# A hybrid block on one Trainium2 chip: image 0's chain two slots earlier, image 1's variance to statistics and most of image 0's values behind the first five pairs

## The chip, the cores and the metric

One Trainium2 chip, all 8 cores. Each core runs the same program on 2 of the 16 images. The time is that of the slowest core on the device, in microseconds (us); the kernel before took 374.9 us (median of 3 runs, 374.61 to 375.38).

## The reference

Input x is 16 x 96 x 32 x 32. Two residual blocks follow each other:

```python
x = x + L0(gn(x))   # conv 3x3 of x and of its two mirror images, 96 -> 32 channels each; per direction:
                    # layer norm, Mamba (in_proj, depthwise taps of 4, silu, softplus(dt), scan over
                    # 1024 positions with 64 x 16 states, gate by silu(z), out_proj) + skip * xn;
                    # the three joined to 96 channels, layer norm, proj
x = x + L1(gn(x))   # qkv; three branches of 2 heads of 16: neighbourhood attention with windows
                    # 3, 5, 7 and dilations 1, 2, 3, softmax(q k + bias) v; proj
```

gn is a group norm over groups of 3 channels and all positions; each block needs the statistics of the whole image before it starts.

## The kernel before, in words

A core has 2 images (I = 0, 1) of three directions each, so 6 units (U = 3 I + direction). The scan of a unit is cut into 8 tiles of 128 rows (8 channels x 16 states) by 1024 positions; T = 8 U + t numbers the 48 tiles, and one tile is one slot of the plan. The attention of an image has 25 pairs, a pair being a block of queries with its keys for two heads.

The work of each engine is an in-order list of items, written by `schedule()`. `put` appends items at once to all engines' lists; `at(slot, items, lag)` sets items aside that `finish(slot)` appends at the end of that slot, on TensorE in the slot itself, on the other engines `lag` slots later (1 if nothing is said). An engine passes over items of which it has no part. Waits on semaphores follow from the items. So moving an item in the tables moves all its instructions on all engines, and whatever stands behind it in an engine's list waits with it.

Per scan tile T: `decay` (TensorE spreads dt over the 128 rows into psum, L1076; ScalarE takes the exponential there, L1214 with a_col), `input` (TensorE spreads dt x, L1056; VectorE multiplies by B, L1579), `scan` (VectorE, L1586; GpSimd multiplies the states by C, L1735, but VectorE itself for the last tile, L1590), `sum` (TensorE adds the 16 states of two tiles, L1093, five slots behind). At a unit's end `gate` (VectorE, L1597) multiplies by silu(z). TensorE's list holds one decay, one input and every other slot a group of sums per slot; what else stands in a slot (`front` items, which write one of two psum banks in turn) comes behind the input of the next tile.

Image I's chain from its units to the attention: `out` (TensorE L1104, VectorE L1603), `center` (L1109, squared by ScalarE), `var2` (L1113, ScalarE: logarithm and exponential), `proj` (L1116, VectorE L1610, then added to x on GpSimd and VectorE, L750), `astats`, `agmean`, `agvar`, `ascale` (group norm: VectorE L1439 to L1442 and small operations, TensorE L1120 and L1124), `order` (ScalarE and GpSimd L772 write the normed image in the order of each branch), `qk` (f = 1 the keys, one matmul L1132 per half; f = 0 the queries, three matmuls L1135 per half), then three bf16 parts of queries and keys: `ahi` (ScalarE), `arest` (keys on VectorE L784, queries on GpSimd), `amid` (ScalarE), `alo` (keys on VectorE L788, queries on GpSimd). `qk_load` copies the parts into the layout of the scores, 12 loads of 192 KB on SyncE's queue per image. The keys' rest is kept in `sq`, in which `center` writes its square too:

```python
elif name == "center":
    I, h = item[1:]
    need(act, x1_ready, 2 * I)
    need(act, a_lo_done[1], I)
    A(sq[:, columns(h)], front[0:C, :], ACT.Square).then_inc(act_read, 1)
```

`values` are the value products (TensorE, L1144, 32 columns each), 25 steps per image in groups of 4; `value` copies a branch's values to sbuf (ScalarE). The first scores wait for all 12 loads:

```python
if p == 0:
    pe.wait_ge(qk_loaded, 16 * QK_LOADS * (I + 1))
```

A pair is `score` (TensorE L1160), `pair` (VectorE L1630: bias and maximum; ScalarE: exponential and sum), `shares` (VectorE L1637: reciprocal; GpSimd L1762: product), four pairs later `transpose` (TensorE L1178) and `copy` (VectorE L742 or ScalarE), and every third pair `pv` (TensorE L1201). Image 0's first `pv` is due at pair 8. GpSimd and VectorE are kept off each other by hand in some slots: `after_dve()` lists scan tiles whose product by C waits until a named operation of VectorE is done.

## Time and profile before

| | us |
|---|---|
| median of 3 runs (lowest, highest) | 374.9 (374.61, 375.38) |
| the profiled execution | 374.52 |
| its span on the slowest core, core 6 | 372.7 |
| spans of the eight cores | 366.1 to 372.7 |
| TensorE, matmuls, busy on core 6 | 294.8 (79%) |
| VectorE | 282.9 (76%) |
| ScalarE | 212.5 (57%) |
| GpSimd | 195.4 (52%) |

The span runs from the first to the last instruction of a core; the execution's own time is that of all cores with what lies around them. Busy shares are means over stages with different limits: the stage up to about 262 us is the scans, the rest attention. An f32 matmul stands as two records in the trace. The granted clock is that of TensorE, 1.00 for 2.4 GHz and 0.50 for 1.2 GHz.

### The profile page before, as it was taken

The page shows a single profiled execution, that of the slowest core. Times are in us where ns is not written, and L with a number is a line of the kernel's source. Part 1 is how long each engine was busy: PE and PEld are TensorE (multiplying, and loading weights), DVE is VectorE, ACT ScalarE, POOL GpSimd, SP SyncE. Part 2 cuts the span into 40 slices and gives each one's busy share as a digit, 9 for nine tenths or more (in the row PEclk, how much of TensorE's full clock was granted, in tenths as well). Part 3 has the DMA queues.
Part 4 walks back from the last instruction along what each step waited for, and adds up shares of the span by engine and source line. Part 5 has one row for each costly group of instructions (what it writes and reads, how often), then busy time and mean ns, then how long its engine had stood idle before and what let it go on. Part 6 is the DMA issues. An engine that isn't in the chain of part 4 may idle for free.

```text
span 372.7 us, 4774 instructions; the slowest of 8 cores (366.1 to 372.7 us)
## 1 busy us (share of the span) xinstructions
PE 294.8 (79%) x1494; PEld 122.6 (33%) x1494; DVE 282.9 (76%) x525; ACT 212.5 (57%) x450; POOL 195.4 (52%) x182
## 2 busy tenths in 40 slices
PE   0799999967666776675877697498889989998884
PEld 0533223312110110110121131112257757965652
DVE  3423267885799989999999999998725576787883
ACT  1121486457666584675465474184442898986681
POOL 2200003575368866984865586696421755663560
PEclk9999999997885898988788879659965599996999
DMA  7759531653044704420340062002591029800001
GB/s 190 161 49 84 114 49 44 159 139 86 0 59 91 170 5 78 120 70 14 95 105 0 15 144 55 0 1 47 73 121 14 0 38 124 100 3 20 25 3 42
DMA packets 16251, 25.22 MB, mean 68 GB/s; under 512 B 3006, under 2 KB 10384, under 8 KB 16226
## 3 DMA queue, kind: packets, MB, share of 16 engines
q1 hardware_dynamic: 16082, 24.52, 35.6%
q10 hardware_dynamic: 144, 0.39, 0.4%
q8 instruction: 12, 0.20, 0.2%
q14 instruction: 13, 0.11, 0.1%
HBM read 11.92 MB, written 3.57 MB: 42 GB/s over the span
## 4 chain that ended last, share of the span: by engine, by line
PE 46%; DVE 27%; issue 17%; ACT 5%; POOL 2%; DMA 2%; ACTq 0%; DVEq 0%
DVE hs L1586 11%; PE psum L979 9%; DVE hs L1579 6%; PE psum L1144 4%; PE psum L1178 3%; PE psum L1135 3%; PE psum L1201 3%; PE psum L1093 2%; PE psum L1076 2%; PE psum L1002 2%; DMA xin<-in_x 2%; PE psum L1160 2%; DVE stack L1630 2%; PE psum L1056 2%; PE psum L924 2%
## 5 line engine op out<-in xcount | busy, mean ns | idle before, releaser
L1735 POOL TENSOR_TENSOR hs<-hs,arena 128x1024 f32<-128x1024 f32 x47 | 111.3, 2369 | 60.4 <-DVE hs L1586 21.5
L1586 DVE TENSOR_TENSOR_SCAN hs<-psum,hs 128x1024 f32<-128x1024 f32 x48 | 109.3, 2277 | 1.9 <-ACT psum L1214 1.9
L1214 ACT ACTIVATE psum<-psum,a_col 128x1024 f32<-128x1024 f32 x48 | 51.9, 1083 | 62.6 <-PE psum L1076 58.6
L1579 DVE TENSOR_TENSOR hs<-psum,arena 128x1024 f32<-128x1024 f32 x48 | 58.1, 1211 | 13.0 <-PE psum L1056 8.8
L1762 POOL TENSOR_TENSOR stack<-stack,rden 128x384 f32<-128x384 f32 (+4 forms) x50 | 34.8, 698 | 36.9 <-DVE rden L1637 36.8
L1076 PE MATMUL psum<-stack,pick_dt 96*128 96x512 bf16 x90 | 33.3, 458 | 22.6 <-DVE hs L1586 22.6
L1214 ACT ACTIVATE stack<-stack,mx 128x192 f32<-128x192 f32 (+4 forms) x100 | 41.2, 414 | 9.2 <-DVE mx L1630 9.1
L1056 PE MATMUL psum<-stack,pick_dt 96*128 96x512 bf16 x90 | 32.9, 454 | 13.3 <-DVE hs L1579 13.2
L979 PE MATMUL psum<-early 96*96 96x512 f32 x72 | 36.2, 646 | 1.9 <-DVE early L1501 1.9
L1093 PE MATMUL psum<-hs,consts 128*32 128x512 f32 x192 | 32.4, 756 | 0.1
L1630 DVE CUSTOM_DVE_ANT_0 stack<-psum,bias 128x192 f32<-128x192 f32 (+4 forms) x100 | 27.2, 308 | 5.6 <-PE psum L1160 5.3
L1178 PE MATMUL psum<-consts,stack 128*96 128x128 f32 (+4 forms) x164 | 27.9, 287 | 1.7 <-POOL stack L1762 0.7
L742 DVE COPY xz<-psum 96x512 f32<-96x512 f32 (+1 forms) x32 | 21.7, 680 | 6.8 <-PE psum L1178 6.6
L1076 PEld LDWEIGHTS psum<-stack,pick_dt 96*128 96x128 bf16 x90 | 7.3, 108 | 56.9 <-DVE hs L1586 37.7
L797 POOL TENSOR_TENSOR hs<-hs,part 128x512 f32<-128x512 f32 x1 | 1.2, 1156 | 44.3 <-ACT part L1214 44.3
L1056 PEld LDWEIGHTS psum<-stack,pick_dt 96*128 96x128 bf16 x90 | 6.6, 103 | 50.5 <-DVE hs L1579 29.4
L1144 PEld LDWEIGHTS psum<-wts,early 96*80 96x80 f32 (+4 forms) x164 | 20.0, 208 | 3.9 <-issue 3.2
L1144 PE MATMUL psum<-wts,early 96*80 96x32 f32 (+4 forms) x164 | 20.2, 283 | 0.1
L1178 PEld LDWEIGHTS psum<-consts,stack 128*96 128x96 f32 (+4 forms) x164 | 18.8, 138 | 3.9 <-issue 1.9
L979 PEld LDWEIGHTS psum<-early 96*96 96x96 f32 x72 | 11.8, 175 | 22.4 <-issue 20.4
L1214 ACT ACTIVATION_READ_ACCUMULATOR stack<-stack,mx 128x1 f32 (+3 forms) x100 | 18.9, 189 | 0.0
L1214 ACT ACTIVATE part<-arena 128x512 bf16<-128x512 f32 x20 | 12.1, 623 | 10.9 <-DVE arena L1557 8.4
(184 smaller groups left out, 487.7 us busy)
## 6 DMA issues: line engine op xcount, KB each, us to landing
arena<-bc_scratch SPq DMA_DIRECT2D x10, 512.0 KB
stack<-part SPq DMA_DIRECT2D x24, 192.0 KB, 3.0
qk_st<-parts SPq DMA_DIRECT2D x12, 192.0 KB, 6.2
hs<-parts SPq DMA_DIRECT2D x12, 192.0 KB, 6.6
xn<-xseq SPq DMA_DIRECT2D x4, 512.0 KB, 6.7
xin<-in_x SPq DMA_DIRECT2D x2, 384.0 KB, 7.2
out<-xin SPq DMA_DIRECT2D x4, 192.0 KB, 2.1
plane_scratch<-plane_scratch SPq DMA_DIRECT2D x2, 332.8 KB
```

The source lines that it names most:

```text
L979: i = nc.tensor.matmul(conv_ps[I][h][0:C, :], conv_w[:, tap, :], xpad[:, I, y0 + h * H // 2:y0 + (h + 1) * H // 2, x0:x0 + W], start=tap = ...
L1056: i = nc.tensor.matmul(dx_ps[:, columns(h)], pick_dt[:, t // 2, :], stack[:, v, 1, 2 * h + t % 2, :], start=True, stop=True)
L1076: i = nc.tensor.matmul(dt_ps[T % 2][:, columns(h)], pick_dt[:, t // 2, :], stack[:, U % 2, 0, 2 * h + t % 2, :], start=True, stop=True)
L1093: i = nc.tensor.matmul(y_ps[o:o + CB, :], sum_states[:, m, :], hs[:, (U * TILES + 2 * m + g) % RING, columns(h)], start=m == 0, stop=m == ...
L1144: m = nc.tensor.matmul(front[0:nk, index * CB:(index + 1) * CB], positions(xg[:, br, :], br, i, c), v_w[:, br, :], start=True, stop=True)
L1178: m = nc.tensor.transpose(pt_ps[0:nk, bank(I, p), o:o + nq], sc[0:nq, ring(I, p), h, at:at + nk], ident[0:nq, 0:nq])
L1214: return nc.scalar.activation(out, in_, func, **k)
L1579: tt(hs[:, T % RING, :], dx_ps, bc[:, v, 0, :], ALU.mult).then_inc(u_done, 1)
L1586: nc.vector.tensor_tensor_scan(state, dt_ps[T % 2], state, 0.0, ALU.mult, ALU.add).then_inc(scan_done, 1)
L1630: nc.vector.tensor_tensor_reduce(sc[0:nq, r, h, 0:nk], s_ps[0:nq, bank(I, p), h * SEG:h * SEG + nk], bias(br, i, h), -1.0, 3e38, ALU.add, ...
L1735: tt(state, state, bc[:, v, 1, :], ALU.mult).then_inc(hc_done, 1)
L1762: tt(e, e, rden[0:nq, r, :].rearrange("p (h o) -> p h o", o=1).to_broadcast([nq, HEADS, nk]), ALU.mult).then_inc(norm_done, 1)
```

## The change

Only tables of order change; no operation is added, dropped or resized.

- Unit 5: `in_z` from slot 27 to 24, `in_x` and the tables around it from 29 to 28, `dt` and the exponentials behind it from 31 to 30.
- Image 0: `out` from slots 32 and 34 to 29 and 31, and all behind it two slots earlier (center's first half three): statistics at 38, `qk` at 42 to 45. `ahi` and the loads of the hi parts, `arest`, `amid` and the keys' `alo`, of which most stood behind the last tile, now stand in slots 44 to 47.
- `after_dve()`: the two held products on GpSimd are those of tiles 37 and 38, not 39 and 40.
- Image 1: `var2`, `proj` and `astats` leave the stretch between the last tile and pair 0 for pairs 0, 1 and 2; its group norm, `order` and `qk` follow one or two pairs later than before.
- Image 0's values: one group stays ahead of pair 0 and six stand at pairs 0 to 5, where four groups stood ahead of pair 0 and three at pairs 0 to 2.

```diff
@@ -202,13 +202,13 @@
         first = TILES * (n - 2)
         base = max(first + TILES, 0)
         if n > 1:
-            x_at = first + 5 - (n == 2)
-            at(first + 3 + 3 * (n == 3), ("in_z", n))
+            x_at = first + 5 - (n in (2, 5))
+            at(first + 3 + 3 * (n == 3) - 3 * (n == 5), ("in_z", n))
 
             at(x_at + 1, ("silu_table",), *(("silu_z", U) for U in ((0, 1), (2,), (3, 4), (5,))[n - 2]), lag=0)
             at(x_at, ("in_x", n))
             at(x_at + 1, ("ln_table",), lag=0)
-            at(base - 1, ("dt", n), ("sp_exp", n), ("sp_log", n))
+            at(base - 1 - (n == 5), ("dt", n), ("sp_exp", n), ("sp_log", n))
             at(base + 1, ("bc", n), ("bc_store", n))
         if n > 2:
             at((8, 12, 18)[n - 3], ("xn4", n), lag=0)
@@ -242,21 +242,24 @@
     def slot(U, t):
         return TILES * U + t
 
-    for t, h in ((0, 0), (2, 1)):
-        at(slot(4, t), ("out", 0, h))
-    for t, name, h in ((3, "center", 0), (4, "center", 1), (5, "var2", 0), (6, "var2", 1)):
-        at(slot(4, t), (name, 0, h), lag=0)
-    for t, h in ((6, 0), (7, 1)):
-        at(slot(4, t), ("proj", 0, h))
-    at(slot(5, 0), ("astats", 0), lag=0)
-    at(slot(5, 1), ("agmean", 0), ("zero", 0), lag=0)
-    at(slot(5, 2), ("agvar", 0), ("ascale", 0), lag=0)
-    at(slot(5, 3), ("order", 0, 0), ("order", 0, 2, 0), ("order", 0, 2, 1), lag=0)
-    at(slot(5, 4), ("order", 0, 1), ("order", 0, 2, 2), lag=0)
+    for T, h in ((29, 0), (31, 1)):
+        at(T, ("out", 0, h))
+    for T, name, h in ((32, "center", 0), (34, "center", 1), (35, "var2", 0), (36, "var2", 1)):
+        at(T, (name, 0, h), lag=0)
+    for T, h in ((36, 0), (37, 1)):
+        at(T, ("proj", 0, h))
+    at(38, ("astats", 0), lag=0)
+    at(39, ("agmean", 0), ("zero", 0), lag=0)
+    at(40, ("agvar", 0), ("ascale", 0), lag=0)
+    at(41, ("order", 0, 0), ("order", 0, 2, 0), ("order", 0, 2, 1), lag=0)
+    at(42, ("order", 0, 1), ("order", 0, 2, 2), lag=0)
     for n in range(4):
-        at(slot(5, 4 + n), ("qk", 0, 1 - n // 2, n % 2))
-    at(slot(5, 6), ("ahi", 0, 1), lag=0)
-    at(slot(5, 7), ("qk_load", 0, 1, 0), lag=0)
+        at(42 + n, ("qk", 0, 1 - n // 2, n % 2))
+    at(44, ("ahi", 0, 1), lag=0)
+    at(45, ("qk_load", 0, 1, 0), ("arest", 0, 1), lag=0)
+    at(46, ("ahi", 0, 0), ("amid", 0, 1), lag=0)
+    at(47, ("qk_load", 0, 0, 0), ("arest", 0, 0), ("amid", 0, 0), ("alo", 0, 1), lag=0)
+    at(47, ("qk_load", 0, 1, 1), lag=0)
 
 
     finish(-1)
@@ -293,25 +296,23 @@
     last = UNITS - 1
     fill = values(0, 4)
     put(("sum", last, TAPS - 2), ("sum", last, TAPS - 1),
-        ("ahi", 0, 0), ("arest", 0, 1), ("arest", 0, 0), ("amid", 0, 1), ("qk_load", 0, 0, 0), ("amid", 0, 0), ("gate", last),
-        ("out", 1, 0), ("out", 1, 1), ("alo", 0, 1), ("alo", 0, 0), ("zero", 1), *(("qk_load", 0, f, m) for m in (1, 2) for f in (1, 0)))
-    for name in ("center", "var2"):
-        put((name, 1, 0), (name, 1, 1), *fill.pop(0))
-    put(("proj", 1, 0), ("proj", 1, 1), ("astats", 1))
-    put(*fill.pop(0), *fill.pop(0))
+        ("alo", 0, 0), ("gate", last),
+        ("out", 1, 0), ("out", 1, 1), ("zero", 1), ("qk_load", 0, 0, 1), ("qk_load", 0, 1, 2), ("qk_load", 0, 0, 2))
+    put(("center", 1, 0), ("center", 1, 1), *fill.pop(0))
+    at(pair(0, 0), ("var2", 1, 0), ("var2", 1, 1), lag=0)
+    at(pair(0, 1), ("proj", 1, 0), ("proj", 1, 1))
     for n, steps in enumerate(fill):
         at(pair(0, n), *steps)
-
-
-    at(pair(0, 0), ("agmean", 1))
-    at(pair(0, 1), ("agvar", 1))
-    at(pair(0, 3), ("ascale", 1), lag=0)
+    at(pair(0, 2), ("astats", 1), lag=0)
+    at(pair(0, 2), ("agmean", 1))
+    at(pair(0, 3), ("agvar", 1))
+    at(pair(0, 4), ("ascale", 1), lag=0)
     for n, items in enumerate(([("order", 1, 0)], [("order", 1, 1)], [])):
-        at(pair(0, 3 + n), *items, ("order", 1, 2, n), lag=0)
+        at(pair(0, 5 + n), *items, ("order", 1, 2, n), lag=0)
     for n in range(4):
-        at(pair(0, 6 + 2 * n), ("qk", 1, 1 - n // 2, n % 2))
-
-    for f, first in ((1, 9), (0, 13)):
+        at(pair(0, 7 + 2 * n - n // 2), ("qk", 1, 1 - n // 2, n % 2))
+
+    for f, first in ((1, 10), (0, 13)):
         for n, name in enumerate(("ahi", "arest", "amid", "alo")):
             at(pair(0, first + n), (name, 1, f), lag=0)
     for n, f, m in ((11, 1, 0), (13, 1, 1), (14, 1, 2), (15, 0, 0), (17, 0, 1), (17, 0, 2)):
@@ -370,7 +371,7 @@
             if name and base + lag >= 0:
                 out[base + lag] = name, n
 
-    out[39], out[40] = ("x1", 0), ("gv", 0)
+    out[37], out[38] = ("x1", 0), ("gv", 0)
     return out
```

In the changed kernel all lines from the tenth on have a number higher by one. Three places show what this does to the engines' lists. A row is one instruction as it stands in the list, with its line and tiles; x says how many alike follow each other.

TensorE from the last slots to the first scores; `early` is the image in branch order (keys' and queries' products), `yg` the gated units, `ys` the output, `sq` the square. Before:

```order
L1093 MATMUL psum<-hs,consts 32x512 x4
L1135 MATMUL psum<-early,wts 96x512 x2
L1135 MATMUL psum<-early,q_turned 96x512
L1093 MATMUL psum<-hs,consts 32x512 x8
L1104 MATMUL psum<-yg,wts 32x512 x6
L1109 MATMUL psum<-ys,consts 96x512 x2
L1144 MATMUL psum<-wts,early 96x32 x8
L1113 MATMUL psum<-sq,consts 96x512 x2
L1144 MATMUL psum<-wts,early 96x32 x8
L1116 MATMUL psum<-ys,proj_w 96x512 x2
L1144 MATMUL psum<-wts,early 80x32 x16
L1160 MATMUL psum<-qk_st 128x192 x2
```

With the change:

```order
L1136 MATMUL psum<-early,wts 96x512 x2
L1136 MATMUL psum<-early,q_turned 96x512
L1077 MATMUL psum<-stack,pick_dt 128x512 x2
L1100 MATMUL psum<-xz,d_diag 128x512
L1057 MATMUL psum<-stack,pick_dt 128x512 x2
L1077 MATMUL psum<-stack,pick_dt 128x512 x2
L1094 MATMUL psum<-hs,consts 32x512 x12
L1105 MATMUL psum<-yg,wts 32x512 x6
L1110 MATMUL psum<-ys,consts 96x512 x2
L1145 MATMUL psum<-wts,early 96x32 x8
L1161 MATMUL psum<-qk_st 128x192 x2
L1161 MATMUL psum<-qk_st 128x160 x2
```

The second query product stood between the last sums; it now stands ahead of the last two tiles' decays and an input. Behind the sums, one group of values instead of four stands ahead of the first scores, and variance and projection come after them.

VectorE from the last tile's input product on. Before:

```order
L1579 TENSOR_TENSOR hs<-psum,arena 128x1024
L1586 SCALAR_TENSOR_TENSOR hs<-psum,hs 128x1024 x2
L1590 TENSOR_TENSOR hs<-hs,arena 128x1024
L784 TENSOR_TENSOR sq<-early,parts 96x1024
L1597 TENSOR_TENSOR yg<-psum,xz 128x512
L1603 SCALAR_TENSOR_TENSOR ys<-xseq,wts,psum 96x512 x2
L788 TENSOR_TENSOR parts<-sq,parts 96x1024
L1610 TENSOR_TENSOR ys<-psum,sq 96x512 x2
L750 TENSOR_TENSOR xin<-ys,xin 96x512
```

With the change, from the keys' rest on:

```order
L785 TENSOR_TENSOR sq<-early,parts 96x1024
L1580 TENSOR_TENSOR hs<-psum,arena 128x1024
L1587 SCALAR_TENSOR_TENSOR hs<-psum,hs 128x1024
L1580 TENSOR_TENSOR hs<-psum,arena 128x1024
L1587 SCALAR_TENSOR_TENSOR hs<-psum,hs 128x1024
L789 TENSOR_TENSOR parts<-sq,parts 96x1024
L1587 SCALAR_TENSOR_TENSOR hs<-psum,hs 128x1024
L1591 TENSOR_TENSOR hs<-hs,arena 128x1024
L1598 TENSOR_TENSOR yg<-psum,xz 128x512
L1604 SCALAR_TENSOR_TENSOR ys<-xseq,wts,psum 96x512 x2
L1631 ISA stack,mx<-psum,bias 128x192
```

The keys' rest and low part (`parts`) stood behind the last product and behind the output; they now stand two slots and one scan ahead of the last scan, and pair 0 follows the output directly.

ScalarE, from a half of the keys' product on (`early<-psum`, q_bias: a product read). Before:

```order
L1214 ACTIVATE psum<-psum,a_col 128x1024
L1214 ACTIVATE early<-psum,q_bias 96x512
L1214 ACTIVATE parts<-early 96x1024
L1214 ACTIVATE psum<-psum,a_col 128x1024
L1214 ACTIVATE early<-psum,q_bias 96x512 x2
L1214 ACTIVATE parts<-early 96x1024
L1214 ACTIVATE parts<-sq 96x1024
L1214 ACTIVATE parts<-rest 96x1024
```

With the change:

```order
L1215 ACTIVATE psum<-psum,a_col 128x1024
L1215 ACTIVATE early<-psum,q_bias 96x512
L1215 ACTIVATE psum<-psum,a_col 128x1024
L1215 ACTIVATE early<-psum,q_bias 96x512
L1215 ACTIVATE parts<-early 96x1024
L1215 ACTIVATE parts<-sq 96x1024
L1215 ACTIVATE psum<-psum,a_col 128x1024
L1215 ACTIVATE parts<-rest 96x1024
```

Before, one product was read between the last two exponentials; now a product, the queries' high part and the keys' middle part stand between them.

## Rows read from the trace of the kernel before

**Rows 1.** Cores: span and mean granted clock of core 0 and core 6.

```profile
core 0: 366.1 us, clock 0.886
...
core 6: 372.7 us, clock 0.872
```

**Rows 2.** Core 6 by stretches: us, busy and (instructions) per engine, clock, DMA.

```profile
232.00:236.00 4.00, 1.34 (x12) 0.44 (x4) 3.93 (x6) 0.78 (x1) 2.34 (x1) 1.00 0.00 0
236.00:253.00 17.00, 13.73 (x37) 3.40 (x38) 15.92 (x16) 9.76 (x15) 14.04 (x14) 0.50 0.00 0
273.00:298.00 25.00, 24.59 (x112) 17.65 (x112) 9.69 (x46) 13.28 (x41) 8.35 (x14) 0.52 0.33 37
298.00:325.00 27.00, 25.59 (x266) 19.19 (x266) 19.31 (x95) 24.16 (x85) 15.88 (x20) 1.00 0.73 90
```

**Rows 3.** Core 6, TensorE at the handover: start us, us, line, count, [idle before].

```profile
263.74 1.93 PE L1093 MATMUL psum<-hs,consts 128*32 128x512 f32 x16
266.57 1.92 PE L1104 MATMUL psum<-yg,wts 128*32 128x512 f32 x12 [0.90 <-DVE yg L1597]
268.57 1.93 PE L1109 MATMUL psum<-ys,consts 96*96 96x512 f32 x4
270.33 1.47 PE L1144 MATMUL psum<-wts,early 96*96 96x32 f32 x16
273.05 3.24 PE L1113 MATMUL psum<-sq,consts 96*96 96x512 f32 x4 [1.25 <-ACT sq L1214]
276.09 2.66 PE L1144 MATMUL psum<-wts,early 96*96 96x32 f32 x16
278.56 3.71 PE L1116 MATMUL psum<-ys,proj_w 96*96 96x512 f32 x4
...
286.27 0.77 PE L1160 MATMUL psum<-qk_st 96*128 96x192 bf16 x4
```

**Rows 4.** Core 0, TensorE: its last sums and its first scores.

```profile
264.47 1.92 PE L1093 MATMUL psum<-hs,consts 128*32 128x512 f32 x16
...
283.03 0.77 PE L1160 MATMUL psum<-qk_st 96*128 96x192 bf16 x4 [2.00 <-DMA qk_st<-parts]
```

**Rows 5.** Core 6, DMA queue from 266 to 281 us: packets, MB, share of 16 engines.

```profile
q1 hardware_dynamic: 1008, 1.77, 97.0%
```

**Rows 6.** Core 6, ScalarE: exponentials (a_col), a product read, parts written.

```profile
245.79 1.09 ACT L1214 ACTIVATE psum<-psum,a_col 128x1024 f32<-128x1024 f32 x1 [1.45 <-PE psum L1076]
...
254.24 1.09 ACT L1214 ACTIVATE psum<-psum,a_col 128x1024 f32<-128x1024 f32 x1 [2.47 <-PE psum L1076]
...
259.26 1.09 ACT L1214 ACTIVATE psum<-psum,a_col 128x1024 f32<-128x1024 f32 x1 [2.25 <-PE psum L1076]
...
263.85 0.68 ACT L1214 ACTIVATE early<-psum,q_bias 96x512 f32<-96x512 f32 x1 [2.91 <-PE psum L1135]
...
265.53 1.04 ACT L1214 ACTIVATE parts<-sq 96x1024 bf16<-96x1024 f32 x1
```

**Rows 7.** Core 6, VectorE from the last scan on, then GpSimd beside it.

```profile
260.38 2.29 DVE L1586 TENSOR_TENSOR_SCAN hs<-psum,hs 128x1024 f32<-128x1024 f32 x1 [0.96 <-ACT psum L1214]
262.70 1.23 DVE L1590 TENSOR_TENSOR hs<-hs,arena 128x1024 f32<-128x1024 f32 x1
263.85 1.22 DVE L784 TENSOR_TENSOR sq<-early,parts 96x1024 f32<-96x1024 f32 x1
...
269.20 3.00 DVE L788 TENSOR_TENSOR parts<-sq,parts 96x1024 bf16<-96x1024 f32 x1
...
259.50 2.35 POOL L1735 TENSOR_TENSOR hs<-hs,arena 128x1024 f32<-128x1024 f32 x1 [0.95 <-DVE hs L1586]
...
268.99 2.13 POOL L788 TENSOR_TENSOR parts<-rest,parts 96x1024 bf16<-96x1024 f32 x1 [1.17 <-ACT parts L1214]
```

**Rows 8.** Core 6, TensorE: one group of sums at half and at full clock.

```profile
249.75 1.94 PE L1093 MATMUL psum<-hs,consts 128*32 128x512 f32 x8
...
259.15 1.07 PE L1093 MATMUL psum<-hs,consts 128*32 128x512 f32 x8
```

## The prediction

> **What bounds the kernel now.** I read first the spans of all cores, then the granted clock over the span, then one stretch after the other, and last single instructions where one stage hands over to the next. The time is that of the slowest core, core 6 with a span of 372.7 us; core 0 needs 366.1 us for the same work [rows 1]. The profiled execution took 374.52 us, 1.8 us more than its span, and lies 0.4 us under the median of 374.9 us; sums below are made against 374.5 us.
>
> Up to about 262 us VectorE scans without a pause and sets the pace. Then comes the handover from the scans to the attention pairs. There TensorE is the bound: it is busy for 24.59 of the 25 us from 273 on and for 25.59 of the 27 us after that, while VectorE has work for 9.69 of the 25 [rows 2]. And over those 25 us TensorE runs at 1.2 instead of 2.4 GHz: the granted clock is 0.52, and 1.00 behind them [rows 2]. That is where core 0 is quicker: it starts its last sums 0.7 us later than core 6 and its first scores 3.2 us earlier, after waiting 2.00 us for the loads of queries and keys [rows 3, 4]. On core 6 the loads had ended by 281 us, five microseconds before its first scores at 286.27 us, so TensorE's list, not the loads, sets them [rows 3, 5].
>
> So a change of order helps only if it fills one of TensorE's gaps or keeps its clock up. The change adds and removes no work. What it brings forward, the loads and VectorE's first pairs, is not what the slow core waits for; what it moves behind the first pairs is TensorE's work, and that stays to be done before pair 6 either way.
>
> **The change part by part.**
>
> *The chain of image 0, two or three slots earlier (a slot is one scan tile, 3.3 to 4.2 us).* Output, layer norm, projection, statistics and the turning for attention go from slots 32 to 44 to slots 29 to 42. VectorE's instructions there are the same ones beside the same scans, TensorE has spare time in those slots (1.34 of 4 us busy at 232 to 236 [rows 2]): nothing. The light stretch with the clock at half, 236 to 253 us [rows 2], moves forward with it: nothing either, as VectorE is the bound there. The input products of unit 5 (one to three slots earlier) and GpSimd's two waits for VectorE's statistics (two slots earlier, with them) go the same way. SyncE's queue keeps its order.
>
> *Both query products (three f32 matmuls each) go from slots 46 and 47 to slots 44 and 45.* ScalarE's exponentials follow each other in 5.02 us when a query product stands between them (254.24 to 259.26 [rows 6]). In the order after the change two such steps stand between the exponentials of tiles 44 and 46: 245.79 + 2 x 5.02 = 255.8 us, against 254.24 before. Behind it ScalarE now reads the product, writes the queries' high part and the keys' middle part before the last exponential; these three follow each other from 263.85 to 266.57 us, 2.7 us [rows 6]. So 256.9 + 2.7 = 259.6, against 259.26. That is under half a microsecond, if the products run at 2.4 GHz.
>
> *The keys' rest and low part go on VectorE between the scans.* They took 1.22 us and 3.00 us [rows 7]. The second one ran beside GpSimd's product of 2.13 us, which had started 0.21 us ahead and ended at 271.12; 1.08 us later VectorE's was done. So VectorE had stood still while GpSimd worked, and the operation itself costs 1.1 us. Before, both were spent where VectorE had time. Now the rest (1.2 us) fits where VectorE would wait for the query product, but the low part waits for the middle part (259.6), and by then GpSimd has started its product of tile 46 at about 259.3, which takes 2.35 us [rows 7]: VectorE gets on at 261.6, is done at 262.7, the last scan (2.29) ends at 265.0 and the last product at 266.2 us. It ended at 263.9 before: **+2.3 us**. Bounds: +0.5 without that collision; +7 if the products run at 1.2 GHz and GpSimd's own low part, which falls due at about the same time as the last product, is first there as well. That this is a lock and not a slower rate is what the Trainium skill says too (SBUF — State Buffer, "SBUF: two separate sides"): VectorE with two SBUF inputs and GpSimd exclude each other for a whole instruction, whoever starts first. By that rule this part costs the +2.3 above and the sum is 379.4 us; without a lock it would be +0.5 and 377.6 us. The trace's 3.00 against 1.22 us agrees with the lock.
>
> *TensorE's gap.* This is the point on which my forecast rests. Before, a query product fills the time while VectorE finishes, and the last two groups of sums follow at once, at 263.74 [rows 3]. Now only two groups of sums of 1.07 us [rows 8] stand behind the last decay, the second done at about 260.3, and then nothing until the last product is there at 266.2: six microseconds. Before, TensorE was busy for 1.34 us of 232 to 236, and then the clock was half [rows 2]; the same came after the narrow value matmuls and the idle 1.25 us before 273 us [rows 3]. So I expect 1.2 GHz from about 265 us on, some 8 us earlier than now. What stands there then costs, from rows at both levels:
> - the last sums, 8 records: 1.94 against 1.07 us [rows 8]. The gate followed the last product after 1.8 us (two groups of sums); with one group at half clock after 2.0: **+0.2**;
> - the output matmuls, 1.92 us at full clock [rows 3]: times 1.8 as for the sums, 3.4: **+1.5**;
> - the centring, 1.93 us; the projection, of the same shape and number, took 3.71 us at half clock [rows 3]: **+1.8**;
> - the first 16 value matmul records, 1.47 against 2.66 us [rows 3]: **+1.2**;
> - the gap of 1.25 us ahead of the variance goes, since ScalarE's square no longer waits for the keys' low part on VectorE, done at 272.20 [rows 3, 7], and scores stand between: **-1.2**; the variance runs all at half clock, 3.7 for 3.24: **+0.4**.
>
> *Variance, projection, statistics and values behind pairs 0 to 5.* On TensorE these are the same matmuls in another order, none dropped: nothing, except that VectorE and ScalarE now work on pairs while TensorE does them, so that TensorE waits less for maxima later. From 273 to 325 us it was idle for 0.41 + 1.41 us in all [rows 2], which bounds the gain; of the 1.8 us I take **-1.3**.
>
> *The loads.* Nine of the twelve moved 1.77 MB from 266 to 281 us at 119 GB/s, 1.67 us each [rows 5]. Now their middle ones can start when the queries' high part is written, at about 258.6, and end at 258.6 + 15.1 + some 1.4 to land = 275 us. The first scores come, by the terms above, at about 279: covered. At full clock they would come at about 274 and wait a microsecond.
>
> Sum: +2.3 +0.2 +1.5 +1.8 +1.2 -1.2 +0.4 -1.3 = +4.9, so 374.5 + 4.9 = 379.4; I say 379.5 us.
>
> **The rivals.**
> *The clock comes back (faster).* Output and centring, 7 us on end without a gap, are dense work. In the trace the clock is full again behind 253 us, where sums and key products had been TensorE's work, and it did not return during the variance and the projection from 273 to 282 us, dense as they are [rows 2, 3]. The Trainium skill (TensorE: Matmul & The Clock Gate, "Part 1: The HAM clock gate") has it that activity releases the throttle; by that rule 7 us of dense matmuls could end the slow stretch ahead of the values. If so on all cores, the handover looks like core 0's. Core 0 took 366.1 - 264.5 = 101.6 us from its last sums to its end [rows 1, 4]; core 6 from 263.7 would, with +2.3, end at 367.6, and 369.5 us is the time, up to 372 with a later fall on some core. Against it: the slowest of eight cores counts, and variance and projection did not lift it. It decides from the point where the first value matmuls take 1.5 instead of 2.7 us. 0.24.
>
> *No fall, no gain.* If the gap is shorter than I think and the fall comes as before around 273, the terms at half clock go, and +2.3, the gap's -1.2 and the -1.3 are left: 374.3 us, no change. 0.08.
>
> *Products at half clock in slots 44 and 45 and two collisions.* At 1.94 for 1.07 us [rows 8] a query product of some 2.8 us takes 5.1: up to +2.3 for each of two, +1.9 for the second collision; of these 6.5 about half would lie behind other waits: 383 us. 0.16.
>
> **How the numbers follow.** Forecast 0.52 (377 to 382), its heavy form 0.16, clock back 0.24, no change 0.08. Both signs hold much, so the forecast's own range is 377 to 382; the range for 8 in 10 is 371 to 384. A measurement of this kernel tells 0.2% (0.7 us) from no change; slower by more 0.68, within 0.06, faster 0.26.
>
> **What would show it.** In the profile after: the last product of VectorE ending near 266 and its low part of the keys taking over 2 us; TensorE idle some 6 us ahead of the last sums; a clock near 0.5 from there to about 300 on nearly all cores; the first scores at 278 to 280, without a wait for loads; VectorE and ScalarE working on pairs from then, with waits for TensorE. I am wrong if the output and centring matmuls take 2 us each, if the first scores wait for a load, or if TensorE had real gaps from 286 on that the pairs now fill.

## The result: slower, and why the profile after says so

The changed kernel takes 385.63 us (median of 5 runs, 383.79 to 386.63), against 374.9 us: a ratio of 1.0251, 95% interval 1.0213 to 1.0289. I had forecast slower, but 379.5 us and at most 384. Medians are over all runs of a kernel; a ratio is taken over those that lie within 1.5% of its quickest and in which no group of four cores was slowed as a whole. The profiled execution took 384.82 us. In each of the five runs one or two of the eight cores need over 380 us and the others 371 to 378, and which they are changes from run to run. In the profiled one they are cores 4 and 6:

```profile
core 0: 372.0 us, clock 0.885
core 1: 372.7 us, clock 0.883
core 2: 372.7 us, clock 0.886
core 3: 372.1 us, clock 0.865
core 4: 380.9 us, clock 0.852
core 5: 377.0 us, clock 0.864
core 6: 383.0 us, clock 0.848
core 7: 374.8 us, clock 0.863
```

Two things are to be explained, then: why a usual core needs 373.8 us (median of these eight) instead of 369.7, and why one or two need nine more. Lines of the changed kernel stand one higher than in the rows before the prediction.

TensorE of core 6 at the handover, to hold against [rows 3]:

```profile
261.78 1.06 PE L1094 MATMUL psum<-hs,consts 128*32 128x512 f32 x8
270.54 1.94 PE L1094 MATMUL psum<-hs,consts 128*32 128x512 f32 x8 [7.70 <-DVE hs L1591]
273.37 3.63 PE L1105 MATMUL psum<-yg,wts 128*32 128x512 f32 x12 [0.90 <-DVE yg L1598]
276.93 2.08 PE L1110 MATMUL psum<-ys,consts 96*96 96x512 f32 x4
278.85 1.47 PE L1145 MATMUL psum<-wts,early 96*96 96x32 f32 x16
280.15 0.48 PE L1161 MATMUL psum<-qk_st 96*128 96x192 bf16 x4
...
289.78 0.30 PE L1121 MATMUL psum<-small,consts 96*96 96x2 f32 x2 [1.33 <-DVE small L1443]
...
291.42 1.83 PE L1145 MATMUL psum<-wts,early 96*121 96x32 f32 x8 [1.17 <-ACT xn L1215]
```

The last sums wait 7.70 us for VectorE and run at half clock, as does the output. But centring takes 2.08 us and the first values 1.47: the clock is back before them. The first scores come at 280.15 us, without a wait for a load, 6.1 us earlier than in [rows 3]. Behind them TensorE waits for the statistics (1.33 us) and for ScalarE's copy of values (1.17 us). The stretches of core 6, then of core 0 (columns as in [rows 2]):

```profile
core 6 of [0, 1, 2, 3, 4, 5, 6, 7], span 383.0 us
...
266.00:270.00 4.00, 0.00 (x0) 0.00 (x0) 3.96 (x2) 0.66 (x1) 3.31 (x2) 0.59 1.07 121
270.00:277.00 7.00, 5.57 (x21) 0.96 (x21) 1.83 (x3) 0.40 (x1) 3.33 (x4) 0.50 0.86 116
277.00:290.00 13.00, 11.39 (x88) 7.59 (x88) 7.08 (x24) 6.74 (x20) 2.77 (x3) 1.00 0.01 2
290.00:304.00 14.00, 12.47 (x71) 9.98 (x72) 6.69 (x38) 10.09 (x37) 8.33 (x15) 0.52 0.00 1
304.00:324.00 20.00, 18.74 (x177) 13.09 (x174) 12.37 (x60) 15.77 (x51) 10.16 (x12) 0.99 0.63 86
324.00:338.00 14.00, 14.00 (x108) 12.11 (x107) 6.66 (x38) 8.30 (x35) 4.96 (x8) 0.53 0.42 50
```

```profile
core 0 of [0, 1, 2, 3, 4, 5, 6, 7], span 372.0 us
...
324.00:338.00 14.00, 13.15 (x160) 10.28 (x158) 10.87 (x63) 10.91 (x51) 7.59 (x11) 0.96 0.14 17
```

The clock is full from 277 to 290 us, where before it was at half [rows 2], and falls again at 290 us. From 324 to 338 us TensorE is busy for all of 14.00 us on core 6, at 0.53, and gets through 108 records; core 0 does 160 in the same 14 us at 0.96. From pair 8 to pair 24, in which that stretch lies, the slow cores lose 4.3 to 6.0 us to the others. That is about half of the nine: core 6 loses another 2.8 us behind pair 24, where the clock falls once more (about 348 to 356 us), and its scans end 1.8 us later than on the median core.

By stages (a pair's mark is the start of its reciprocal on VectorE, counted from pair 0):

| us | core 6 before | core 6 after | difference | difference of the medians of eight cores |
|---|---|---|---|---|
| last product ends at | 263.9 | 270.4 | +6.5 | +5.9 |
| to the gate | 1.8 | 2.1 | +0.3 | +0.3 |
| to the first scores | 20.5 | 7.6 | -12.9 | -12.6 |
| to pair 8 | 15.2 | 24.3 | +9.0 | +9.1 |
| to pair 24 | 27.5 | 34.9 | +7.4 | +3.0 |
| to the end | 43.7 | 43.7 | 0.0 | -2.2 |

On core 6 the differences, taken before rounding, add up to the 10.3 us between the spans of 372.7 and 383.0. (Those of the medians need not add up.) From pair 8 to 24 cores 4 and 6 take 34.9 us and the other six 28.9 to 30.6. On the usual core the cost behind pair 8 is in large part only moved: before, the clock fell for 4 to 8 us behind 334 us on six of the eight cores, and after the change these falls are gone from all but cores 4 and 6.

Where does the later end of the scans come from? The start of the scan of tile 36 is the place to count from, as the median core is there at 216.6 us before and at 216.5 after. From it to the end of the last product the median core takes 46.6 us before and 52.3 after, 5.7 more. Of these, 1.7 us come between tiles 36 and 40: half a microsecond is work that stood between tiles 40 and 44 before, VectorE waits on seven cores for an input product (0.28 to 1.50 us; on two before, 1.00 us), and an operation that it shares with GpSimd is held up longer by GpSimd's part (core 6, before and after):

```profile
219.23 1.17 DVE L803 TENSOR_TENSOR part<-arena,part 128x512 bf16<-128x512 f32 x1
```

```profile
220.55 1.82 DVE L804 TENSOR_TENSOR part<-arena,part 128x512 bf16<-128x512 f32 x1
```

Another 2.1 us come between tiles 44 and 47 and 1.9 in the last product itself.

### The profile page after: what moved, and what is told of

Its sections match the earlier page's. It is cut to its first block, busy times and chain, and to the rows that moved or that the text cites. A ratio compares the mean times of both kernels' runs of the same rounds, so it can differ in the third digit from the quotient of the medians.

```text
span 383.0 us, 4775 instructions; the slowest of 8 cores (372.0 to 383.0 us)
## 1 busy us (share of the span) xinstructions
PE 299.2 (78%) x1494; PEld 123.3 (32%) x1494; DVE 284.1 (74%) x525; ACT 212.7 (56%) x450; POOL 197.4 (52%) x182
## 4 chain that ended last, share of the span: by engine, by line
PE 46%; DVE 23%; issue 15%; ACT 10%; POOL 2%; DMA 1%; ACTq 0%; DVEq 0%; POOLq 0%
DVE hs L1587 9%; PE psum L980 9%; DVE hs L1580 4%; PE psum L1179 4%; PE psum L1145 3%; PE psum L1077 3%; PE psum L1094 3%; PE psum L1202 2%; PE psum L1136 2%; ACT early L1215 2%; ACT psum L1215 2%; PE psum L1057 2%; ACT stack L1215 2%; PE psum L1003 2%; PE psum L1023 2%
## 5 line engine op out<-in xcount | busy, mean ns | idle before, releaser
L1736 POOL TENSOR_TENSOR hs<-hs,arena 128x1024 f32<-128x1024 f32 x47 | 113.2, 2409 | 64.3 <-DVE hs L1587 25.0
L1763 POOL TENSOR_TENSOR stack<-stack,rden 128x384 f32<-128x384 f32 (+4 forms) x50 | 34.9, 700 | 54.0 <-DVE rden L1638 53.9
L1057 PE MATMUL psum<-stack,pick_dt 96*128 96x512 bf16 x90 | 33.1, 456 | 15.0 <-DVE hs L1580 14.9
L1094 PE MATMUL psum<-hs,consts 128*32 128x512 f32 x192 | 33.4, 778 | 7.8 <-DVE hs L1591 7.7
L743 DVE COPY xz<-psum 96x512 f32<-96x512 f32 (+1 forms) x32 | 21.8, 682 | 16.2 <-PE psum L1179 15.8
L1179 PE MATMUL psum<-consts,stack 128*96 128x128 f32 (+4 forms) x164 | 30.8, 310 | 1.5 <-POOL stack L1763 0.7
L1077 PEld LDWEIGHTS psum<-stack,pick_dt 96*128 96x128 bf16 x90 | 7.0, 105 | 51.1 <-DVE hs L1587 34.9
L1179 PEld LDWEIGHTS psum<-consts,stack 128*96 128x96 f32 (+4 forms) x164 | 20.8, 149 | 3.5 <-issue 1.7
L1145 PE MATMUL psum<-wts,early 96*80 96x32 f32 (+4 forms) x164 | 19.4, 274 | 2.1 <-ACT xn L1215 1.2
L1145 PEld LDWEIGHTS psum<-wts,early 96*80 96x80 f32 (+4 forms) x164 | 19.1, 197 | 5.1 <-issue 1.6
```

What stands on the lines that cost most here:

```text
L1057: i = nc.tensor.matmul(dx_ps[:, columns(h)], pick_dt[:, t // 2, :], stack[:, v, 1, 2 * h + t % 2, :], start=True, stop=True)
L1077: i = nc.tensor.matmul(dt_ps[T % 2][:, columns(h)], pick_dt[:, t // 2, :], stack[:, U % 2, 0, 2 * h + t % 2, :], start=True, stop=True)
L1094: i = nc.tensor.matmul(y_ps[o:o + CB, :], sum_states[:, m, :], hs[:, (U * TILES + 2 * m + g) % RING, columns(h)], start=m == 0, stop=m == ...
L1145: m = nc.tensor.matmul(front[0:nk, index * CB:(index + 1) * CB], positions(xg[:, br, :], br, i, c), v_w[:, br, :], start=True, stop=True)
L1179: m = nc.tensor.transpose(pt_ps[0:nk, bank(I, p), o:o + nq], sc[0:nq, ring(I, p), h, at:at + nk], ident[0:nq, 0:nq])
L1736: tt(state, state, bc[:, v, 1, :], ALU.mult).then_inc(hc_done, 1)
```

## The experiments

Theory behind all of them: the loss adds up from a later end of the scans, a serial chain in the first pairs and a fall of the clock behind pair 14. Rivals: the chain alone, or what was moved behind the pairs alone. Each ratio is to the kernel before, on the same chip, with its 95% interval.

**e1, chain and parts only.** Image 1 is put back ahead of the pairs:

```diff
-    put(("center", 1, 0), ("center", 1, 1), *fill.pop(0))
-    at(pair(0, 0), ("var2", 1, 0), ("var2", 1, 1), lag=0)
-    at(pair(0, 1), ("proj", 1, 0), ("proj", 1, 1))
+    for name in ("center", "var2"):
+        put((name, 1, 0), (name, 1, 1), *fill.pop(0))
+    put(("proj", 1, 0), ("proj", 1, 1), ("astats", 1))
...
```

> The chain of image 0 and the parts of queries and keys as after the change; variance, projection, statistics and values of image 1 ahead of the first pair, as before. Theory (the loss adds up from three places: a later end of the scans, a serial chain in pairs 2 to 5, a fall of the clock behind pair 12): the last product stays 5.4 us behind the start of the last scan, the clock falls near 265 us and comes back in the centring, as after; the first scores come near 286 us, about where they were before, and the pairs run as before, pair 8 to pair 24 in 27.5 us: 376 us (373 to 379), ratio 1.003. Rival 1 (the tighter chain and the parts between the scans are the cause): 382 us or more. Rival 2 (only what was moved behind the first pairs costs): the scans' end is made up for elsewhere, 375 us or less.

377.02 us, ratio 1.0014 (0.9986 to 1.0041), as the theory had it. Last product 268.8 us (median of the cores), first scores to pair 8 14.9 us, pair 8 to 24 27.5 us on every core. Both costs in the pairs come from image 1. The first part of the theory does not stand as a loss of its own, though: the last product ends as late as in the change, and the handover makes up for it, with 15.1 us from the gate to the first scores (median) for 20.5 before.

**e2, image 1 only.** The reverse: the kernel before with the change's part on image 1.

> Only image 1's variance, projection, statistics and values behind the first five pairs; image 0's chain and the parts as before. Theory: gate at 265 to 266 us on core 6 as before, but the first scores then wait for the loads of queries and keys, which end at 281 us as before; TensorE is ready near 274 us, so some 5 us idle; the pairs then run as after the change (24.3 us from the first scores to pair 8, with waits of 1.3 and 1.2 us of TensorE for statistics and for the copy of values): 381 us (378 to 385), ratio 1.016. Rival 1 (the tighter chain is the cause): 375 us.

388.12 us, ratio 1.0319 (1.0270 to 1.0369): worse than theory and rival said. The wait for the loads is there, twice the size I gave it (TensorE of core 7, then its stretches):

```profile
284.82 0.77 PE L1158 MATMUL psum<-qk_st 96*128 96x192 bf16 x4 [10.35 <-DMA qk_st<-parts]
```

```profile
core 7 of [0, 1, 2, 3, 4, 5, 6, 7], span 384.8 us
...
274.00:284.00 10.00, 0.47 (x6) 0.36 (x5) 0.87 (x1) 1.08 (x2) 0.99 (x3) 0.61 0.97 112
284.00:314.00 30.00, 28.69 (x143) 21.10 (x144) 12.77 (x64) 17.29 (x57) 11.68 (x19) 0.50 0.00 1
```

What I had missed is what follows: the pairs start at half clock and stay there for 30 us. Without the early parts the new order of image 1 costs more still.

**e3, GpSimd's rest of the queries one slot earlier**, in the change:

```diff
-    at(46, ("ahi", 0, 0), ("amid", 0, 1), lag=0)
-    at(47, ("qk_load", 0, 0, 0), ("arest", 0, 0), ("amid", 0, 0), ("alo", 0, 1), lag=0)
+    at(46, ("ahi", 0, 0), ("amid", 0, 1), ("arest", 0, 0), lag=0)
+    at(47, ("qk_load", 0, 0, 0), ("amid", 0, 0), ("alo", 0, 1), lag=0)
```

It was aimed at this collision in the changed kernel, VectorE's last product taking 3.13 instead of 1.23 us beside GpSimd's rest:

```profile
267.27 3.13 DVE L1591 TENSOR_TENSOR hs<-hs,arena 128x1024 f32<-128x1024 f32 x1
```

```profile
264.00 3.23 POOL L1736 TENSOR_TENSOR hs<-hs,arena 128x1024 f32<-128x1024 f32 x1 [2.28 <-DVE hs L1587]
267.20 2.11 POOL L785 TENSOR_TENSOR rest<-early,parts 96x1024 f32<-96x1024 f32 x1
```

> The change, with GpSimd's rest of the queries one slot earlier, ahead of its product of tile 46 instead of behind it. Theory: VectorE's last product takes 1.23 us instead of 3.13 and ends 3.5 us behind the start of the last scan, so everything behind it comes 1.9 us earlier: 383.7 us, ratio 1.020 to before. Rival (the end of the scans is not on the path, the loads or the clock set the first scores): under 0.5 us of gain, 385.5 us.

378.94 us, ratio 1.0097 (1.0067 to 1.0126): by the medians a gain of more than twice what I expected, and not for my reason. The collision moved ahead of the last scan (VectorE of core 6, then GpSimd):

```profile
263.93 3.73 DVE L789 TENSOR_TENSOR parts<-sq,parts 96x1024 bf16<-96x1024 f32 x1
267.59 2.27 DVE L1587 TENSOR_TENSOR_SCAN hs<-psum,hs 128x1024 f32<-128x1024 f32 x1
269.90 1.22 DVE L1591 TENSOR_TENSOR hs<-hs,arena 128x1024 f32<-128x1024 f32 x1
```

```profile
262.15 2.13 POOL L785 TENSOR_TENSOR rest<-early,parts 96x1024 f32<-96x1024 f32 x1 [0.44 <-ACT parts L1215]
264.25 2.33 POOL L1736 TENSOR_TENSOR hs<-hs,arena 128x1024 f32<-128x1024 f32 x1
```

The last product ends no earlier (median 270.2, against 268.6 us after). What changed is that no core is slow any more: in 88 core spans of this kernel's runs the longest is 378.6 us, and in 96 of e8, which has the same edit, 379.4, while 8 of 40 of the changed kernel's lie over 381. No core has more than 30.6 us between pair 8 and 24; the median core, 374.1, is no quicker than the change's. So some 5 us or more of the loss are the long slow stretch near 324 us on some core (2.9 us above the kernel before in e3, 8.0 in e9 and 10.7 in the first measurement), and it hangs on a shift of an instruction 60 us earlier.

**e4, the parts late**, in the change: the rest, middle and low parts, and the queries' high part, go back behind the last sums.

> The change, but the parts of queries and keys (rest, middle, low) behind the last sums as before, so that only the query products and high parts are early. Theory: no collision with VectorE's last product and 1.2 us of the keys' rest less between the scans, so the gate comes some 3 us earlier than after the change, but the loads of the middle and low parts end near 281 us and the first scores wait for them; 382 us (379 to 385), ratio 1.02. Rival (the parts between the scans are the whole loss): 377 us or less.

386.31 us, ratio 1.0262 (1.0216 to 1.0307), above the 379 to 385 us that I had given. The first scores wait 4.33 us for the loads on core 6, and the clock is at 0.50 from 284 to 310 us: e2 again. From tile 36 the last product ends after 49.1 us (median), for 52.3 after the change and 46.6 before: of the later end of the scans some 3 us are the parts', the rest, 2 to 2.5 us, the tighter chain's.

**e5, e1 with e3's edit.**

> Image 0's chain and the parts as in the change, GpSimd's rest of the queries one slot earlier (e3), image 1 ahead of the pairs (e1). Theory: e1's 377 us with the collision at the last product gone, 1.9 us earlier throughout: 375 us, ratio 0.996, a little better than before. Rival (e3's gain of 5.6 us over the change was more than the collision, since it also kept the clock up behind pair 12, and e1 has no fall there): under 1 us of gain, ratio 1.000.

377.81 us, ratio 1.0048 (1.0004 to 1.0091): the rival. As in e3 the last product comes no earlier (270.3 us), and e1 had no slow stretch to lose.

**e6, image 1's values at other pairs**, in e3:

```diff
-    for n, steps in zip((14, 15, 17, 18, 20, 21, 22), values(1, 4)):
+    for n, steps in zip((14, 15, 18, 19, 20, 21, 22), values(1, 4)):
```

> e3 with the third group of image 1's values one pair later (18 instead of 17), so that TensorE does not wait 0.65 us for ScalarE's copy. Theory (this short wait among the small value matmuls is what lets the clock fall near 322 us): the wait is gone and the clock stays at 1.00 from 305 to 335 us on all cores; pair 8 to pair 24 in 28 us instead of 30; 377.0 us, ratio 1.004. Rival (the fall has to do with the value matmuls themselves, whose order in time hardly changes): the clock falls near 322 to 326 us again, 379 us, ratio 1.010.

380.88 us, ratio 1.0119 (1.0057 to 1.0181). The clock does what the theory said, on all eight cores, and still the kernel is no quicker than e3, nor did the rival's reason hold; core 4 of e6:

```profile
320.00:326.00 6.00, 5.79 (x84) 5.00 (x84) 4.81 (x27) 5.95 (x23) 4.99 (x6) 1.00 1.09 125
326.00:336.00 10.00, 9.12 (x114) 7.15 (x106) 7.75 (x45) 8.21 (x39) 5.25 (x8) 1.00 0.30 36
```

The median core gained 1.2 us between pair 8 and 24 (29.4 for 30.6) and lost 1.4 behind it: on five cores the clock now falls near 340 us, as it does before the change on six. The wait of 0.65 us that stood in the changed kernel at 322 us cannot be the trigger by itself: e6 has one of 0.69 us up to 327.4 us on core 4 and no fall behind it, and core 1 of the changed kernel has the wait of 0.65 us, up to 321.2 us, and a clock of 1.00 from 315 to 335.

**e7, TensorE's two waits in the first pairs taken away**, in e3:

```diff
-    at(pair(0, 2), ("agmean", 1))
-    at(pair(0, 3), ("agvar", 1))
-    at(pair(0, 4), ("ascale", 1), lag=0)
+    at(pair(0, 3), ("agmean", 1))
+    at(pair(0, 4), ("agvar", 1))
+    at(pair(0, 5), ("ascale", 1), lag=0)
...
-        return 2
+        return 1 if item[2] == 2 else 2
```

> e3 with two waits of TensorE among the first pairs taken away: the statistics of image 1 (two small matmuls and the scale) one pair later each, and the third branch's values in another PSUM bank. Theory (these idle stretches at 286 to 291 us let the clock fall for 14 us): clock 1.00 until at least 295 us, first scores to pair 8 in 20 us instead of 24.3; 375 us, ratio 1.000. Rival (the small value matmuls or the wait for maxima let it fall anyway): waits gone, but the clock at 0.5 from 287 to 302 us again; gain only the waits' 2 us, 377 us.

383.18 us, ratio 1.0140 (1.0056 to 1.0224), so no better than e3. The waits shrank from 1.33 and 1.17 us to 0.39 and none, and the first scores to pair 8 take 21.8 us (median) for 24.3. But the clock falls at 287 to 293 us all the same, and four cores have a new fall, from 315 to 318 us on, behind a stretch of 11 us or more in which the trace shows no idle time of TensorE. Core 0:

```profile
304.00:315.00 11.00, 11.00 (x107) 7.89 (x106) 7.22 (x30) 7.42 (x24) 3.63 (x4) 1.00 0.73 109
315.00:318.00 3.00, 3.00 (x23) 2.43 (x25) 1.53 (x7) 2.38 (x7) 3.00 (x4) 0.50 1.07 120
```

**e8, TensorE's gap filled**, in e3:

```diff
...
+    put(("fill", 24), on=("pe",))
...
+                elif name == "fill":
+                    pe.wait_ge(u_done, NTILES)
+                    for n in range(item[1]):
+                        nc.tensor.matmul(dx_ps[:, columns(n % 2)], pick_dt[:, 0, :], pick_dt[:, 0:4, :].rearrange("p a b -> p (a b)"), start=True, stop=True)
```

> e3 with 24 dense matmuls (128 x 512, bf16, results not used) on TensorE between the last but one and the last group of sums, where it is idle for 8 us. They should take 5.1 us. Theory (the idle stretch is what lets the clock fall at 265 us): clock 1.00 through the last sums, output and centring: last sums 1.07 instead of 1.94 us, output 1.9 instead of 3.6, so the first scores 2.5 us sooner behind the gate (5.5 instead of 8); then they wait for nothing; about 2 us gained, 377 us, ratio 1.004. Rival (the clock falls whatever TensorE does): no change, 379 us.

378.86 us, ratio 1.0095 (1.0056 to 1.0133), as e3. The filler's 24 matmuls end 5.35 us after their start, and TensorE is then idle for 3.15 us; core 1:

```profile
269.74 1.16 PE L1096 MATMUL psum<-hs,consts 128*32 128x512 f32 x8 [3.15 <-DVE hs L1597]
271.78 3.63 PE L1111 MATMUL psum<-yg,wts 128*32 128x512 f32 x12 [0.88 <-DVE yg L1604]
275.35 2.96 PE L1116 MATMUL psum<-ys,consts 96*96 96x512 f32 x4
```

On this core and three others the clock stayed up longer, through the last sums (1.16 us), and so was at half through the output and part of the centring (2.96 us). On the other four it fell in the gap, the sums took 1.94 us as without filler, and centring ran at nearly full clock (2.08). What the sums gained, output and centring lost. The filler did not prevent the fall, so what a handover with the clock at full would give is not shown.

**e9, the change once more.**

> The changed kernel itself once more, beside the variants on one chip. Theory (its loss has a part that is there in each execution, since of eight cores one or two always have a long stretch of half clock behind pair 14): ratio 1.02 to 1.03 again, one or two cores at 381 to 385 us. Rival (the first figure owed several us to its chip or to chance, as the profile of e3 differs from it by few instructions): ratio near e3's 1.010.

384.43 us over 11 runs, ratio 1.0153 (1.0103 to 1.0202) over the five quickest of them; the medians give 384.43 / 376.42 = 1.021. 11 of 88 core spans lie at 381 us or more. Theory's way, though two runs of eleven escaped (378.57 and 379.87 us).

**e10, e6's edit in the change alone.**

> The change with the third group of image 1's value matmuls one pair later (18 instead of 17), and nothing else. Theory (these narrow matmuls in two neighbouring pairs are where the clock falls at 322 to 327 us): no core at half clock from 305 to 335 us, pair 8 to pair 24 in 29.5 us on every core, and the cores with 34.9 us gone; ratio 1.010, against 1.025 for the change. Rival (the fall is only put off to 340 us, or this was not the loss): ratio over 1.018.

383.13 us, ratio 1.0179 (1.0137 to 1.0222): the theory's 1.010 fails, and the rival's bound of 1.018 is met within the interval. In the profiled run no core is slow at 322 us, but two fall at 326 us and stay so until 336 (33.0 us from pair 8 to 24). The edit moves the stretch and shortens it, and that is all.

**e11, the chain alone.** As e1, and the parts late as in e4.

> Image 0's chain, its query products and high parts in the change's slots; rest, middle and low parts behind the last sums, and image 1 ahead of the pairs, as before. Theory (the query products in slots 44 and 45 hold up tiles 45 and 46 and so the last scan, as in e4: some 2 to 4 us): gate 3 to 5 us later than before; loads end near 281 us and first scores at 285 to 288 us; the pairs as before: 377 us, ratio 1.002, no better than e1. Rival (the tighter chain costs nothing by itself, the parts between the scans do): last scan no later than before, 374 us, ratio 0.995.

373.86 us, ratio 0.9933 (0.9906 to 0.9960): faster than both kernels, and my theory wrong by 3 us. (Of the high parts only the keys' is early in it.) The last product ends at 266.3 us, 3.5 later than before, of which 1.1 were there at the scan of tile 36 and 2.1 come behind it, and the gate comes at 269.3. From there it is 15.0 us to the first scores, against 20.5 before (all medians). TensorE of core 6:

```profile
266.36 1.51 PE L1093 MATMUL psum<-hs,consts 128*32 128x512 f32 x8 [4.82 <-DVE hs L1590]
270.03 3.63 PE L1104 MATMUL psum<-yg,wts 128*32 128x512 f32 x12 [2.16 <-DVE yg L1597]
273.60 2.08 PE L1109 MATMUL psum<-ys,consts 96*96 96x512 f32 x4
275.51 1.47 PE L1144 MATMUL psum<-wts,early 96*96 96x32 f32 x16
276.81 1.94 PE L1113 MATMUL psum<-sq,consts 96*96 96x512 f32 x4
278.59 1.47 PE L1144 MATMUL psum<-wts,early 96*96 96x32 f32 x16
279.89 1.94 PE L1116 MATMUL psum<-ys,proj_w 96*96 96x512 f32 x4
```

Variance, second values and projection take 1.94, 1.47 and 1.94 us, for 3.24, 2.66 and 3.71 in [rows 3]. The clock falls while TensorE waits and is back for the dense work. Before, six cores were at half clock for some 24 us on end, from 269 to 273 us on; here every core has some 8 to 12 us from 261 to 267 us on, part of it waiting, and another 7 to 11 us from 285 to 287 us on. In this execution, the quickest of the twelve, all eight spans lie between 367.2 and 369.4 us, against 366.1 to 372.7; over the runs that count in the ratio the longest span is 369.4 to 373.2 us, and 371.6 to 375.7 for the kernel before on the same chip.

**e12, e7 with e6's edit.**

> e7 (rest of the queries earlier, statistics of image 1 one pair later, third branch's values in another bank) with image 1's third group of values at pair 18. Theory (what was left of the loss in e7 is the clock's falls near 315 and 339 us): first scores to pair 8 in 20 us, no half clock from 303 to 335 us, cores at 369 to 374 us; ratio 0.997. Rival (the falls come back near 340 us): 378 us, ratio 1.006.

378.09 us, ratio 1.0069 (1.0042 to 1.0097): the rival's. In the profiled run four cores have a fall near 340 us, and each of them another at 314 to 327.

**e13 and e14, the halves of image 1 apart**, in the change: e13 puts all values of image 0 ahead of the pairs again, e14 puts variance, projection and statistics ahead, with everything that hangs on them as before.

> The change with all value matmuls of image 0 ahead of the first pair; variance, projection and statistics of image 1 behind it as in the change. Theory (the narrow value matmuls among the pairs cost: they tie the first pairs to ScalarE's copies and are where the clock falls near 288 us and stays down 14 us): first scores 4 to 5 us later than in the change (285 us), but pair 8 no later (300 to 303 us); no half clock from 290 to 300 us; ratio 1.005 to 1.01. Rival (the later statistics, order and projections of image 1, one pair later, are the cost, since they push work behind pair 12): pair 8 to pair 24 in 30 us or more as in the change, ratio 1.015 or more.

> The change with variance, projection and statistics of image 1 ahead of the first pair and everything behind them in the pairs of before; the values of image 0 behind the first pairs as in the change. Theory (values are the cost): ratio 1.015 or more, clock at half from 288 to 300 us. Rival (the statistics' lateness is the cost): pair 8 to 24 in 28 us and ratio 1.005 or less.

389.10 us, ratio 1.0280 (1.0228 to 1.0332; the medians give 1.035), and 385.93 us, ratio 1.0266 (1.0235 to 1.0296). Neither half is the cause by itself: each alone is at least as bad as both. (e13 goes further than undoing one half, as it also puts ahead the three groups that stood at pairs 0 to 2 before the change.) Without values among the pairs TensorE waits 4.60 us for the statistics on core 2 of e13 and 2.90 us on cores 0 and 5, without variance and projection 1.59 and 1.57 us for statistics and a copy (e14, core 2):

```profile
298.73 0.33 PE L1119 MATMUL psum<-small,consts 96*96 96x2 f32 x2 [4.60 <-DVE small L1441]
```

```profile
286.36 0.30 PE L1119 MATMUL psum<-small,consts 96*96 96x2 f32 x2 [1.59 <-DVE small L1441]
...
288.87 2.34 PE L1143 MATMUL psum<-wts,early 96*80 96x32 f32 x16 [1.57 <-ACT xseq L1213]
```

and the clock is at half from some 277 to 284 us until 308 to 314 on seven cores of e13, and from 283 to 288 until 307 to 316 on all of e14.

**e15, e11 with the keys' rest in slot 45, and e16, e11 again.**

```diff
-    at(45, ("qk_load", 0, 1, 0), lag=0)
+    at(45, ("qk_load", 0, 1, 0), ("arest", 0, 1), lag=0)
```

> The chain alone (e11) with the rest of the keys on VectorE in slot 45, where VectorE waits 0.9 to 1.4 us for the input product. Theory (a rest that falls into these waits is free, and the one of 3.14 us behind the last product, which holds up the gate by 1 us, goes): gate 1 us earlier, ratio to before 0.991. Rival (anything of VectorE between the last scans takes back the gain, as in e1): ratio 1.000.

> The chain alone once more. Theory (a real gain: the clock falls before the last sums and is back for centring, variance, projection and values, which before ran at half clock on most cores): ratio 0.990 to 0.996. Rival (chance or that chip): 0.998 or more.

373.60 us, ratio 0.9937 (0.9911 to 0.9964), and 374.19 us, ratio 0.9961 (0.9941 to 0.9980). The chain's gain came again, at 0.4 to 0.7%; e16 lies at the upper edge of what I had given. With the rest in slot 45 the gate follows the last product in 2.1 us on most cores instead of 3.0; the interval does not tell the two kernels apart. From tile 36 the last product ends after 49.0 us in e15 and 49.1 in e16, and after 52.0 in e1. So what takes the chain's gain back in e1 is in the other parts: the middle and low ones, the queries' high part and rest. Which of them, beyond the 1.9 us of the queries' rest at the last product, no run here separates.

## Why the prediction was right in direction and wrong in size

The step that failed most for the result is the stretch behind the moved work: the prediction has a term of -1.3 us for the pairs and nothing at all behind pair 6, with no other reason than that no work is added. Core 6 took 7.4 us more between pairs 8 and 24. The sum of +4.9 us against the measured +10.3 on core 6, place by place: end of the last product +2.3 forecast, +6.5 measured; to the gate +0.2 and +0.3; from the gate to pair 8 +2.4 and -3.9; from pair 8 to 24 nothing and +7.4; behind it nothing and 0.0. So three places were wrong, one of them in the other direction. That the sign of the whole came out right is partly luck: with the miss from the gate to pair 8 alone the sum would have been -1.4 us.

- **Last product, +2.3: mis-sized.** It was +6.5 on core 6 and +5.9 in the median. On core 6, 1.3 us of it was there at the scan of tile 36 already (218.4 for 217.1 us), on the median core nothing. The earlier chain, which I had put at nothing, costs 2 to 2.5 us: in e11, where no part stands between the scans, the last product ends 2.1 us later behind tile 36 than before, 1.4 of it lost by tile 40 and 1.0 behind tile 44, with VectorE waiting 0.64 and 1.36 us for input products on core 6, behind the query products in slots 44 and 45. I had priced those at "under half a microsecond". 1.9 us is a collision of GpSimd's rest of the queries with the last product; I had named one there only in the heavy bound, and with another operation. My +2.3 was for a collision at the keys' low part, and that took 1.20 us, because GpSimd did the waiting (3.23 us).
- **Gap, last sums, output: right.** Idle for 7.70 us where I said six, sums 1.94 and output 3.63 us at half clock for 1.94 and 3.4.
- **Centring +1.8, values +1.2, variance +0.4: failed.** They took 2.08, 1.47 and 1.89 us. The clock was back after sums and output at half clock, the output a dense stretch of 3.6 us. I had argued from variance and projection of before, dense and yet slow. The Trainium skill (TensorE: Matmul & The Clock Gate, "Part 1: The HAM clock gate") has it that activity releases the throttle; with the return at 277 us the trace agrees. So the rival "the clock comes back" described the mechanism, and from the gate to pair 8 the change gained 3.9 us on core 6 (31.9 for 35.8), where my terms made +2.4.
- **Pairs, -1.3: its reason was wrong.** I had TensorE wait less once pairs run beside the moved work. Between the first scores and pair 8 it was idle for 3.15 us on core 6, for 1.33 before, with waits of 1.33 and 1.17 us for statistics and a copy, and its clock was at half again from 290 to 304 us. So the clock's return bought no more than the 3.9 us.
- **Pair 8 to 24: no term at all.** It costs 1.4 to 3.1 us on the usual core, and 7.4 us on the slow ones; the median core gets 2.2 us back behind pair 24. This is why the rival's 369.5 us, or 372 with a later fall on some core, did not come though its mechanism did.
- **Loads: right**, no wait; e2 and e4 show what it costs when they are late.

The collision of VectorE and GpSimd behaves in e3 as in [rows 7]: 3.73 us for an operation of 1.2, which waited for two of GpSimd's in a row and ended 1.08 us behind them. The Trainium skill (SBUF — State Buffer, "SBUF: two separate sides") calls the shared pair an exclusive lock held for the whole instruction; the trace agrees.

Open stays why some cores lose the clock for 3 to 4 us near 324 us, others for 14 and two not at all, and why it falls there while TensorE is busy. The shift of one instruction (e3) and of two small groups (e6) changes it, the wait of 0.65 us does not explain it, and no run here settles it. One thing goes along with it: in the profiles of the change and of e9 all five cores with the long stretch took 7.6 us from the gate to the first scores, the two cores without a fall 7.6 as well, and the other nine, with the short fall, 7.8 to 8.6. In e3 that time is 7.3 or 8.1 to 8.2 us and never 7.6. So how the clock stands in the handover may decide what happens 45 us later; that is not tested. Not tried was the change with its value matmuls made wide.

## What to carry to other kernels

Ask of each gap that an order makes on TensorE not only how long it is, but what runs behind it: a gap ahead of dense matmuls took the slow stretch onto itself here (e11 and e16, 0.7 and 0.4% faster), while small matmuls and short waits mixed among the pairs ran at half clock for 14 us and more. On eight cores the slowest counts, so a stretch that slows one core in five to one in eight costs the kernel some 5 us in nearly every run; look at the spread of the cores before the mean. And change one thing at a time: of the three ideas in this change the earlier chain alone was worth 0.4 to 0.7%, the early parts took that back (e1), and image 1 behind the pairs cost 1.4 to 2.4% on top of both and 3.2% alone (e2).

## What the runs showed of the hardware

- TensorE's clock can fall to half with no idle time in the trace, in which the ends of matmuls are modelled: core 0 of e7 was busy for 11.00 of 11 us up to 315 us and then ran at 0.50. It can stay there just so: core 6 of the changed kernel was busy for 14.00 of 14 us at 0.53, though behind a wait of 0.65 us. Small value matmuls (96 x 32) stand in both places.
- Variance and projection with values between them did not bring the clock back before [rows 2, 3], yet after the change it is back behind the output matmuls, 3.63 us.
- Filling a gap with 5.35 us of dense matmuls put the fall off by some 5 us (from 260 to 266 us in e3 to 267 to 271 us in e8) and gained nothing: ratio 1.0095 for 1.0097.
